# Two-step attention order with six probability slots in an eight-core transformer block

## The chip, the cores and the metric

The kernel runs as one program on the 8 cores of one Trainium2 chip. Four cores share one of the two batch entries. The metric is the device time of the slowest core, in microseconds. Engines are named as the profile names them: PE (matmul), PEld (its weight load), DVE, ACT, POOL, and SP, which only issues DMAs. PE's clock has two levels, 1.2 and 2.4 GHz; the granted clock of a stretch is given as a share of the higher one.

## The reference, cut to what matters

Tokens x are [2, 2048, 256] in float32, and four blocks are added to them one after the other, each on the layer norm of x: attention A, a feed forward, attention B, the same feed forward again.

```python
def fp4_quant_dequant(x):                     # blocks of 16 along the last dim
    scale = maximum(max(abs(xb)) / 6.0, 1e-12)
    return grid[searchsorted(mid, abs(xb / scale))] * sign(xb) * scale
def fp4_linear(x, w): return fp4_quant_dequant(x) @ fp4_quant_dequant(w).T

def attn_a(x):   # latent: 8 heads, 2 key groups of latent size 32
    scores = where(causal, q @ k.T * 128**-0.5, min)
    return softmax(scores) @ v @ wo
def attn_b(x):   # rotary: 16 heads of 16, one key head
    return softmax(where(causal, rope(q) @ rope(k).T / 4, -inf)) @ v @ Wo + bo
def ffn(x): return fp4_linear(silu(fp4_linear(x, w_gate)) * fp4_linear(x, w_up), w_down)
x = x + attn_a(layernorm(x)); x = x + ffn(layernorm(x))
x = x + attn_b(layernorm(x)); x = x + ffn(layernorm(x))
```

The softmax is exact: scores are exponentiated after the row's own maximum is subtracted, values are summed, and the sum divides the result.

## The kernel before, in words

Each phase is a block of its own: load, latent attention (A), feed forward, rotary attention (B), feed forward. A block begins on all engines when the one before has ended on all of them; the time between is that of a barrier.

**Work of an attention.** Queries are cut into 4 chunks c. Latent has 8 units (head group g, chunk c), two per chunk; rotary has 4, one per chunk. Unit u has 4(c+1) steps (u, n), one for each tile of 128 keys: 80 steps for latent, 40 for rotary. A step is 4 score banks of 128 x 512 (`scores`, L806, with the causal mask at L810 in the last four steps of a unit), 4 exponentials on ACT into one slot of `probs` (L899), 4 heads of `values` in 32-column groups of PE (L825; the profile counts 8 instructions in the latent attention), and for latent `sums`, a product with ones (L843). The scores pass through 3 PSUM banks (SCORE_BANKS), so score number i waits for the exponential of score i-3. For the units in PAIRED, POOL adds the probabilities of two neighbouring steps (L955) and one block of sums serves both.

**Row maxima.** Before the scores of a unit can be formed, its row maxima must stand in the stack of queries. They come from `pieces` (L758, mask at L764): products of up to 128 x 512 into a small ring of PSUM slots (3 latent, 4 rotary), each read by DVE with reduce_max (L1091). When all pieces of a unit are read, a `turn` follows (DVE L1101, PE L771, DVE L1106 and L1109, then two DMAs from SP, L652). There are 320 pieces in the latent and 160 in the rotary attention.

**Division.** After a unit's last sums, ACT copies them out (`keep`, `keep_sums`), SP sends them to another shape (`invert`, L659), DVE takes the reciprocal (L1151), SP sends it through memory and back (`spread`, L664 and L669), and POOL multiplies (`divide`, L961).

**Weights.** DVE quantizes the feed forward's weights in the latent block, in 12 parts: 0 to 7 are w_gu, 8 to 11 w_down (L487 to L495, L1128, L1129). PE transposes them afterwards: `turn_gu` 0 to 5 (L779, the first waits for 8 parts) and `turn_down` (L790, waits for 12 parts). DVE splits or copies the results (L1031 and L1033, L1142).

**Order.** plan(att) walks through the steps with a model of PE's and DVE's time and writes one list of operations. Every engine runs its own operations of that list in that order (L852 PE, L872 ACT, L973 POOL, L1156 DVE, L643 SP). While it walks, `take` puts a piece or another small job behind an operation when its slot is modelled free. `read_until` forces the pieces and the turn of the unit AHEAD steps ahead into the list before the next scores. Only the order reaches the chip, not the model's times.

In the plan before, a step s is laid out as 3 scores, (a sum), values of step s-1, the fourth score, (sums of s-1), with pieces wherever they fit. Weights are taken only when no projections or pieces are left.

## Time and profile before

| | us |
|---|---|
| median of 3 runs | 864.04 (854.6 to 865.0) |
| span of the profiled execution, slowest of its cores | 860.1 (cores 847.6 to 860.1) |
| PE busy | 748.6 (87%) |
| DVE busy | 622.2 (72%) |
| ACT busy | 307.6 (36%) |
| POOL busy | 304.0 (35%) |
| latent attention, from the span's start | until 421 |
| rotary attention | about 590 to 795, first score at 656.8 |

No time of its own is kept for the profiled execution, so its span stands for it; the span is 3.9 below the median of the runs. The rows are those of core 0, the slowest. A row gives the start in the span, the busy time, the engine, the line, the tiles written and read, the shapes and a count; in square brackets stands the idle time just before it and what ended it. Rows of PE overlap, since matmuls are pipelined: what one costs is the step from start to start.

### The profile page before, as it was taken

How to read it: one execution, taken by the hardware profiler on the slowest of the kernel's cores; microseconds unless marked ns; L12 is line 12 of the kernel's file. 1: busy time of each engine (PE TensorE's matmuls, PEld its weight loads, DVE VectorE, ACT ScalarE, POOL GpSimd, SP SyncE). 2: the span in 40 equal slices, each digit the busy share in tenths (PEclk: the TensorE clock that was granted, in tenths of full speed). 3: DMA queues.
4: the chain of work that ended last, by engine and by line, in shares of the span. 5: the costliest groups of instructions: out<-in, count | busy, mean ns of one | idle time of the engine just before them, and what ended most of it. 6: DMA issues, size and time to landing. Idle time of an engine off the chain costs nothing. (4 is left out here: it accounts for less than half of the span.)

```text
span 860.1 us, 11377 instructions; the slowest of 8 cores (847.6 to 860.1 us)
## 1 busy us (share of the span) xinstructions
PE 748.6 (87%) x3979; PEld 404.9 (47%) x3986; DVE 622.2 (72%) x1174; ACT 307.6 (36%) x622; POOL 304.0 (35%) x226
## 2 busy tenths in 40 slices
PE   0898999999999999969779999985867999988776
PEld 0654555545454543323467777764542232322564
DVE  0683656777878789967479999984877999800595
ACT  0112223455445455636223222221112255587121
POOL 0330014446536447300167887861330000010241
PEclk9987867999999999979889999997877999999888
DMA  8370004003000000000040000000121000010000
GB/s 238 99 169 2 2 1 106 16 14 93 15 1 14 2 14 2 1 13 2 10 147 1 0 1 1 1 1 0 44 57 31 2 14 9 6 39 1 13 7 18
DMA packets 33254, 25.89 MB, mean 30 GB/s; under 512 B 18992, under 2 KB 27568, under 8 KB 32944
## 3 DMA queue, kind: packets, MB, share of 16 engines
q1 hardware_dynamic: 32432, 23.60, 10.4%
q0 software_dynamic: 768, 1.57, 0.8%
q8 instruction: 33, 0.54, 0.3%
q14 instruction: 21, 0.17, 0.1%
HBM read 14.71 MB, written 1.41 MB: 19 GB/s over the span
## 5 line engine op out<-in xcount | busy, mean ns | idle before, releaser
L1091 DVE TENSOR_REDUCE latent_piece_max<-latent_ps_slot 128x1 f32<-128x512 f32 (+3 forms) x320 | 176.5, 602 | 60.7 <-PE latent_ps_slot L764 36.2
L899 ACT ACTIVATE latent_probs<-latent_ps_scores 128x512 f32<-128x512 f32 (+3 forms) x320 | 153.0, 538 | 186.9 <-PE latent_ps_scores L810 76.8
L955 POOL TENSOR_TENSOR latent_probs<-latent_probs 128x2048 f32<-128x2048 f32 (+2 forms) x30 | 111.0, 3700 | 155.8 <-ACT latent_probs L899 155.8
L806 PE MATMUL latent_ps_scores<-latent_q_stack,latent_k_stack 98*128 98x512 f32 (+3 forms) x320 | 122.7, 433 | 4.4 <-DMA latent_q_stack<-latent_max_part 3.2
L758 PE MATMUL latent_ps_slot<-latent_k_stack,latent_q_stack 96*128 96x512 f32 (+3 forms) x320 | 123.3, 437 | 1.5 <-DVE latent_piece_max L1091 0.6
L899 ACT ACTIVATE rotary_probs<-rotary_ps_scores 128x512 f32<-128x512 f32 (+3 forms) x160 | 77.9, 537 | 85.1 <-PE rotary_ps_scores L810 60.1
L1091 DVE TENSOR_REDUCE rotary_piece_max<-rotary_ps_slot 128x1 f32<-128x512 f32 x160 | 97.3, 675 | 7.5 <-PE rotary_ps_slot L758 4.3
L758 PEld LDWEIGHTS latent_ps_slot<-latent_k_stack,latent_q_stack 96*128 96x128 f32 x320 | 61.7, 206 | 66.3 <-issue 62.9
L806 PEld LDWEIGHTS latent_ps_scores<-latent_q_stack,latent_k_stack 98*128 98x128 f32 x320 | 63.5, 205 | 44.6 <-ACT latent_probs L899 32.4
L825 PE MATMUL latent_ps_out<-latent_probs,latent_v_tiles 128*32 128x512 f32 (+3 forms) x640 | 77.1, 555 | 0.2
L758 PE MATMUL rotary_ps_slot<-rotary_k_stack,rotary_q_stack 96*128 96x512 bf16 x160 | 61.4, 410 | 6.9 <-DVE rotary_v_tiles L1085 6.1
L806 PE MATMUL rotary_ps_scores<-rotary_q_stack,rotary_k_stack 98*128 98x512 bf16 (+3 forms) x160 | 51.7, 358 | 7.6 <-ACT rotary_probs L899 4.0
L843 PE MATMUL latent_ps_sums<-latent_probs,ones 128*32 128x512 f32 (+3 forms) x400 | 50.5, 579 | 0.7 <-ACT latent_sums L870 0.7
L1349 PE MATMUL first_f_ps_down<-w_down_T,first_f_hidden_T 128*128 128x256 f32 x192 | 47.3, 398 | 4.2 <-ACT first_f_hidden_T L1371 4.2
L961 POOL TENSOR_TENSOR rotary_out<-rotary_out,rotary_inverse 128x512 f32<-128x512 f32 x3 | 3.8, 1267 | 124.6 <-DMA rotary_inverse<-rotary_inverse 124.6
L1277 POOL TENSOR_TENSOR first_f_source<-first_f_gate,first_f_up 128x320 f32<-128x320 f32 (+1 forms) x32 | 44.3, 1398 | 9.5 <-ACT first_f_up L1366 9.2
L1349 PEld LDWEIGHTS first_f_ps_down<-w_down_T,first_f_hidden_T 128*128 128x128 f32 x192 | 36.3, 196 | 13.7 <-ACT first_f_hidden_T L1371 9.2
L1312 PE MATMUL first_f_ps_gate_up<-w_gate_up_T_high,first_f_x_high 128*128 128x512 f32 (+1 forms) x96 | 41.5, 433 | 1.4 <-ACT first_f_x_high L1360 1.4
L758 PEld LDWEIGHTS rotary_ps_slot<-rotary_k_stack,rotary_q_stack 96*128 96x128 bf16 x160 | 15.4, 102 | 56.8 <-issue 52.3
L825 PE MATMUL rotary_ps_out<-rotary_probs,rotary_v_tiles 128*32 128x512 f32 (+3 forms) x320 | 37.9, 547 | 0.6 <-ACT rotary_probs L899 0.4
L1312 PE MATMUL first_f_ps_gate_up<-w_gate_up_T_low,first_f_x_high 128*128 128x512 f32 (+1 forms) x96 | 37.0, 386 | 0.0
L1290 POOL TENSOR_TENSOR first_f_quantized<-first_f_work,first_f_scale 128x256 f32<-128x256 f32 (+1 forms) x32 | 32.3, 1008 | 11.5 <-DVE first_f_work L1453 10.4
(202 smaller groups left out, 1153.5 us busy)
## 6 DMA issues: line engine op xcount, KB each, us to landing
latent_q_stack<-latent_q_part SPq DMA_DIRECT2D x48, 128.0 KB, 3.1
x_tok<-in_x SPq DMA_DIRECT2D x4, 512.0 KB, 9.0
latent_inverse<-latent_inverse SPq DMA_DIRECT2D x28, 64.0 KB, 2.0
latent_k_stack<-latent_k_part POOLq DMA_DIRECT2D x24, 64.0 KB, 3.0
rotary_q_stack<-rotary_q SPq DMA_DIRECT2D x24, 64.0 KB, 2.8
raw_gu<-in_w_gu SPq DMA_DIRECT2D x1, 1408.0 KB, 13.0
latent_probs<-in_wqT_a SPq DMA_DIRECT2D x1, 1024.0 KB, 9.8
latent_probs<-in_wo_a SPq DMA_DIRECT2D x1, 1024.0 KB, 12.2
```

The source lines that it names most:

```text
L758: last = nc.tensor.matmul(out[:, 0:w], stacks.q[0:MROW, u % att.ring, row * P:(row + 1) * P], stacks.k[0:MROW, g % att.kv_groups, c * CH:c ...
L806: last = nc.tensor.matmul(out[:, :, off:], stacks.k[:, g % att.kv_groups, n * P:(n + 1) * P], att.heads_of(stacks.q[:, u % att.ring, bank ...
L825: last = nc.tensor.matmul(att.heads_of(ps_o[32 * h:32 * h + 32, :], off), stacks.v[:, n, vg:vg + 32], att.heads_of(probs[:, s % att.probs_ ...
L843: last = nc.tensor.matmul(ps_n[32 * h:32 * h + 32, off:CH], kept["ones"][:], probs[:, step_number[u, first] % att.probs_slots, h, off:CH], ...
L899: nc.scalar.activation(att.heads_of(probs[:, s % att.probs_slots, bank], off), att.heads_of(ps_s[number % SCORE_BANKS][:], off), ACT.Exp, ...
L955: nc.gpsimd.tensor_tensor(both, both, more, ALU.add).then_inc(pair_added, 1)
L961: nc.gpsimd.tensor_tensor(o_t[:, u], o_t[:, u], inverse[u % 2][:], ALU.mult).then_inc(divided, 1)
L1091: nc.vector.reduce_max(piece_max[:, u, row, c:c + 1], filled(op)[:, 0:w], AX_X).then_inc(slot_read, 1)
L1277: nc.gpsimd.tensor_tensor(source[:, D + lo:D + hi], gate[b][:, lo:hi], up[b][:, lo:hi], ALU.mult).then_inc(hidden_ready, 1)
L1290: nc.gpsimd.tensor_tensor(by_block(quantized[1 - b][:, lo:hi]), by_block(work[b][:, lo:hi]), spread_blocks(scale[1 - b][:, lo // BLOCK:hi ...
L1312: nc.tensor.matmul(ps_gu[:, span], x_high[b][:, c, :], w[:, c, span], start=c == 0 and w is w_high, stop=False)
L1349: last = nc.tensor.matmul(ps_y[:, 0:D], hidden_t[b][:, c, :], w_down[:, c, :], start=c == 0, stop=c == HB - 1)
```

## The change

The plan is written anew. It now walks in pairs of steps: all 8 scores of two steps, each followed by at most one piece (or more while the model waits for a bank), then the values of the two steps before them, then the sums that became ready (a pair's sums one round later), and then as many pieces as the model finds slots for. AHEAD is 4 steps instead of 1. Unit 7 is paired too, all but its last two steps: 7 more adds on POOL, 7 fewer blocks of sums. `probs` of the latent attention has 6 slots instead of 4. The quantization is split in 9 single operations per part, each taken when the model finds DVE idle, also while pieces are left; `turn_gu` is only taken once the fourth chunk is in the stack. `q_part` moved into the memory of the transposed weights; the quantization has its own two buffers. ACT's `keep` has a place of its own in the list.

```diff
-AHEAD = 1
+AHEAD = 4
-PAIRED = range(1, 7)
+PAIRED = range(1, 8)
+QUANTIZE_NS = (440, 160, 290, 470, 230, 230, 470, 470, 470)
...
-        return self.sums_apart and u in PAIRED and (u < len(self.units) - 1 or n < self.units[u][1] * CHUNK_TILES)
+        return self.sums_apart and u in PAIRED and (u < len(self.units) - 1 or n < (self.units[u][1] + 1) * CHUNK_TILES - 2)
...
-LATENT = Attention("latent", 8, 32, F32R, 2, [(0, 0), (1, 0), (0, 1)], 2, 32, 128 ** -0.5, T, 3, 4, 2, 120.0)
+LATENT = Attention("latent", 8, 32, F32R, 2, [(0, 0), (1, 0), (0, 1)], 2, 32, 128 ** -0.5, T, 3, 6, 2, 120.0)
...
-    column, read_column, read_fixed = 0.42, 1.04, 70.0
-    to_pe, to_dve, stack_time = 150.0, 200.0, 12000.0 if att is LATENT else 14000.0
+    column, read_column, read_fixed = 0.43, 1.04, 60.0
+    to_pe, to_dve, stack_time = 150.0, 250.0, 12000.0 if att is LATENT else 14000.0
+    exp_fixed, exp_column, to_act, switch = 70.0, 0.8, 250.0, 90.0
...
-            weights += [("quantize", n) for n in range(first, first + parts)] + turns
+            weights += [("quantize", n, k) for n in range(first, first + parts) for k in range(len(QUANTIZE_NS))] + turns
...
+            if len(in_stacks) < CHUNKS:
+                return None
+            return max(free, read + to_pe, in_stacks[CHUNKS - 1])
         return read if kind in ("norm", "normalize", "quantize") else free
...
-        options = [jobs for jobs in (projections, reading, weights) if jobs and due(jobs[0]) is not None]
-        if weights in options and (projections or reading):
-            options.remove(weights)
+        options = [jobs for jobs in (projections, reading) if jobs and due(jobs[0]) is not None]
...
+        if weights and due(weights[0]) is not None and (read <= now + 200 if weights[0][0] == "quantize" else due(weights[0]) <= now):
+            issue(weights.pop(0))
+            return True
...
-    def add_sums(u, n):
-
-        work(("sums", u, n), 4 * att.cols(u, n // 2 * 2 if att.paired(u, n) else n) * column + 60)
+    def score(s, bank):
+        nonlocal now, act
+        number = len(exp_done)
+        free = exp_done[number - SCORE_BANKS] + to_pe if number >= SCORE_BANKS else 0
+        while free > now + 100 and take(False):
+            pass
+        now = max(now, free) + att.cols(*steps[s]) * column + 15
+        act = max(act, now + to_act) + exp_fixed + exp_column * att.cols(*steps[s])
+        exp_done.append(act)
+        add(("scores", *steps[s], bank))
+        settle()
+        take(False)
+
+    def values(s):
+        nonlocal now
+        now = max(now, exp_done[GH * s + GH - 1] + to_pe) + 4 * att.cols(*steps[s]) * column
+        add(("values", *steps[s]))
+        u, n = steps[s]
+        if n % 2 and att.paired(u, n):
...
+    def add_sums(s):
+        nonlocal now
+        u, n = steps[s]
+        now += 4 * att.cols(u, n // 2 * 2 if att.paired(u, n) else n) * column
+        add(("sums", u, n))
...
-    pairs = []
-    for s in range(len(steps) + 3):
+    waiting = []
+    for s in range(0, len(steps) + 4, 2):
 
         read_until(steps[min(s + AHEAD, len(steps) - 1)][0])
         if s < len(steps):
-            for bank in range(SCORE_BANKS):
-                score(s, bank)
-            if att.paired(*steps[s]) and s % 2:
-                order.append(("pair", *steps[s]))
-                pairs.append(s)
-        if pairs and s >= pairs[0] + 3:
-            add_sums(*steps[pairs.pop(0)])
-        if 1 <= s <= len(steps):
-            u, n = steps[s - 1]
-            work(("values", u, n), 4 * att.cols(u, n) * column + 60)
-        if s < len(steps):
-
-            for bank in range(SCORE_BANKS, GH):
-                score(s, bank)
-        if 1 <= s <= len(steps):
-            if att.sums_apart and not att.paired(u, n):
-                while pairs:
-                    add_sums(*steps[pairs.pop(0)])
-                add_sums(u, n)
-            elif not att.sums_apart and (s == len(steps) or steps[s][0] != u):
-                divide(u, 5000)
+            for of in (s, s + 1):
+                for bank in range(GH):
+                    score(of, bank)
+        before = s - 2
+        if before >= 0:
+            now += switch
+            ready, waiting = waiting, []
+            if before < len(steps):
+                for of in (before, before + 1):
+                    values(of)
+                    if att.sums_apart:
+                        if not att.paired(*steps[of]):
+                            ready.append(of)
+                        elif of % 2:
+                            waiting.append(of)
+            for of in sorted(ready):
+                add_sums(of)
+            now += switch
+            settle()
+            while take(False):
+                pass
     while weights:
-        take(True)
-    return order + [entry[1] for entry in late]
+        issue(weights.pop(0))
+    return order + [entry[1] for entry in sorted(late, key=lambda entry: entry[0])]
...
-            q_part = [sb(f"q_part{i}", [P, att.buffers, DC, CH], F32R) for i in range(2)]
+            q_part = [kept[w][:].rearrange("p c n -> p (c n)")[:, 0:att.buffers * DC * CH].rearrange("p (b m n) -> p b m n", b=att.buffers, m=DC)
+                      for w in ("w_high", "w_low")]
...
-            work, bits = (part[:, 0].rearrange("p m n -> p (m n)")[:, 0:PART].bitcast(F32) for part in q_part)
+            work, bits = sb("quant_work", [P, PART]), sb("quant_bits", [P, PART])
...
-                        if n == 0 and bank == GH - 1 and u >= 1:
-                            keep(u - 1)
+                    elif op[0] == "keep":
+                        keep(op[1])
...
                 def quantize_weights(op):
-                    n = op[1]
-                    dve.wait_ge(raw.ffn_loaded, 32)
-                    if n == 0:
-
-                        for c in range(CHUNKS):
...
+                    _, n, k = op
                     src = weight_parts[n]
-                    link(quantize(nc, link, src, work, bits, peak[:], scale[:], quotient[:]))
-                    link(nc.vector.tensor_tensor(work, work, bits, ALU.subtract))
-                    nc.vector.tensor_tensor(by_block(src), by_block(work), spread_blocks(scale[:]), ALU.mult).then_inc(settled, 1)
-                    dve.wait_ge(settled, n + 1)
+                    if k == 0:
+                        dve.wait_ge(raw.ffn_loaded, 32)
+                        if n >= 1:
+
+                            dve.wait_ge(settled, n)
+                        ins = nc.vector.tensor_reduce(peak[:], by_block(src), AX_X, ALU.max, apply_absolute_value=True)
...
+                        ins = nc.vector.tensor_tensor(work[:], work[:], bits[:], ALU.subtract)
+                    if k == 8:
+                        nc.vector.tensor_tensor(by_block(src), by_block(work[:]), spread_blocks(scale[:]), ALU.mult).then_inc(settled, 1)
+                    else:
+                        linked[0] += 1
+                        ins.then_inc(quant_step, 1)
 
                 def keep_gu(op):
                     c, first = divmod(op[1], -(-GU_TILES // GH))
                     lo, hi = first * GH * P, min(GU_TILES, (first + 1) * GH) * P
+                    if op[1] == 0:
+
+                        for other in range(CHUNKS):
+                            dve.wait_ge(stacked[other], 16 * n_stacks)
                     split(kept["w_high"][:, c, lo:hi], kept["w_low"][:, c, lo:hi], filled(op)[:, 0:hi - lo])
```

**Place 1, PE in the middle of the latent attention.** L806 (now L835) are scores, L758 (L787) pieces, L825 (L854) values, L843 (L872) sums. Before:

```order
L806 MATMUL latent_ps_scores<-latent_q_stack,latent_k_stack 128x512
L758 MATMUL latent_ps_slot<-latent_k_stack,latent_q_stack 128x512 x2
L806 MATMUL latent_ps_scores<-latent_q_stack,latent_k_stack 128x512
L758 MATMUL latent_ps_slot<-latent_k_stack,latent_q_stack 128x512
L806 MATMUL latent_ps_scores<-latent_q_stack,latent_k_stack 128x512
L758 MATMUL latent_ps_slot<-latent_k_stack,latent_q_stack 128x512
L806 MATMUL latent_ps_scores<-latent_q_stack,latent_k_stack 128x512
L825 MATMUL latent_ps_out<-latent_probs,latent_v_tiles 32x512 x4
L758 MATMUL latent_ps_slot<-latent_k_stack,latent_q_stack 128x512 x3
L806 MATMUL latent_ps_scores<-latent_q_stack,latent_k_stack 128x512 x2
L758 MATMUL latent_ps_slot<-latent_k_stack,latent_q_stack 128x512
L806 MATMUL latent_ps_scores<-latent_q_stack,latent_k_stack 128x512 x2
```

After the change:

```order
L835 MATMUL latent_ps_scores<-latent_q_stack,latent_k_stack 128x512 x2
L787 MATMUL latent_ps_slot<-latent_k_stack,latent_q_stack 128x512
L835 MATMUL latent_ps_scores<-latent_q_stack,latent_k_stack 128x512
L787 MATMUL latent_ps_slot<-latent_k_stack,latent_q_stack 128x512
L835 MATMUL latent_ps_scores<-latent_q_stack,latent_k_stack 128x512
L787 MATMUL latent_ps_slot<-latent_k_stack,latent_q_stack 128x512
L835 MATMUL latent_ps_scores<-latent_q_stack,latent_k_stack 128x512
L787 MATMUL latent_ps_slot<-latent_k_stack,latent_q_stack 128x512
L835 MATMUL latent_ps_scores<-latent_q_stack,latent_k_stack 128x512
L854 MATMUL latent_ps_out<-latent_probs,latent_v_tiles 32x512 x8
L872 MATMUL latent_ps_sums<-latent_probs,ones 32x512 x4
L787 MATMUL latent_ps_slot<-latent_k_stack,latent_q_stack 128x512 x3
```

Eight scores now stand together with one piece behind every one or two of them, and values and sums of two steps follow as one block (x8 and x4); before, one block of values stood between the third and the fourth score of every step.

**Place 2, PE at the end of the latent attention.** L790 (now L819) and L779 (L808) are the transposes of w_down and w_gu; L613 (L642) is the branch that ends the block. Before, with two more rows (values and sums) until the branch:

```order
L790 MATMUL latent_ps_slot<-ident,raw_down 128x128 x2
L790 MATMUL latent_ps_slot<-ident,raw_down 64x128 x2
L806 MATMUL latent_ps_scores<-latent_q_stack,latent_k_stack 128x128
L810 MATMUL latent_ps_scores<-future_k,ident 128x128
L806 MATMUL latent_ps_scores<-latent_q_stack,latent_k_stack 128x128
L810 MATMUL latent_ps_scores<-future_k,ident 128x128
L806 MATMUL latent_ps_scores<-latent_q_stack,latent_k_stack 128x128
L810 MATMUL latent_ps_scores<-future_k,ident 128x128
L825 MATMUL latent_ps_out<-latent_probs,latent_v_tiles 32x256 x4
L806 MATMUL latent_ps_scores<-latent_q_stack,latent_k_stack 128x128
L810 MATMUL latent_ps_scores<-future_k,ident 128x128
L843 MATMUL latent_ps_sums<-latent_probs,ones 32x256 x4
```

After the change:

```order
L808 MATMUL latent_ps_slot<-ident,raw_gu 128x128 x4
L854 MATMUL latent_ps_out<-latent_probs,latent_v_tiles 32x256 x4
L854 MATMUL latent_ps_out<-latent_probs,latent_v_tiles 32x128 x4
L872 MATMUL latent_ps_sums<-latent_probs,ones 32x512 x4
L872 MATMUL latent_ps_sums<-latent_probs,ones 32x256 x4
L872 MATMUL latent_ps_sums<-latent_probs,ones 32x128 x4
L808 MATMUL latent_ps_slot<-ident,raw_gu 128x128 x7
L819 MATMUL latent_ps_slot<-ident,raw_down 128x128 x10
L819 MATMUL latent_ps_slot<-ident,raw_down 64x128 x2
L642 UNCONDITIONAL_BRANCH
```

On DVE the operations between, of the same place after the change (the split of `turn_gu` 5, then the first part of w_down):

```order
L1056 CAST w_gate_up_T_high<-latent_ps_slot 128x512
L1058 TENSOR_TENSOR w_gate_up_T_low<-latent_ps_slot,w_gate_up_T_high 128x512
L1056 CAST w_gate_up_T_high<-latent_ps_slot 128x384
L1058 TENSOR_TENSOR w_gate_up_T_low<-latent_ps_slot,w_gate_up_T_high 128x384
L1147 TENSOR_REDUCE latent_quant_peak<-raw_down 128x22
L1151 TENSOR_SCALAR latent_quant_scale<-latent_quant_peak 128x22
L1153 RECIPROCAL latent_quant_quotient<-latent_quant_scale 128x22
L1155 TENSOR_TENSOR latent_quant_work<-raw_down,latent_quant_quotient 128x352
```

Before, all transposes of weights stood ahead of the last scores. Now `turn_gu` 4 and 5 (x7), the quantization of all four parts of w_down (36 operations on DVE) and all of `turn_down` stand behind the last sums.

**Place 3, DVE in unit 3.** L1091 (now L1116) reads a piece, L1101, L1106 and L1109 (L1126, L1131 and L1134) belong to a turn, L1151 (L1193) is the reciprocal of unit 2's sums. Before:

```order
L1101 TENSOR_REDUCE latent_row_max<-latent_piece_max 128x16
L1106 CAST latent_max_part<-latent_ps_slot 16x128
L1109 TENSOR_TENSOR latent_max_part<-latent_ps_slot,latent_max_part 16x128
L1091 TENSOR_REDUCE latent_piece_max<-latent_ps_slot 128x1 x32
L1151 RECIPROCAL latent_inverse_sq<-latent_sums_sq 128x16
L1091 TENSOR_REDUCE latent_piece_max<-latent_ps_slot 128x1 x16
L1101 TENSOR_REDUCE latent_row_max<-latent_piece_max 128x16
L1106 CAST latent_max_part<-latent_ps_slot 16x128
L1109 TENSOR_TENSOR latent_max_part<-latent_ps_slot,latent_max_part 16x128
```

After the change:

```order
L1116 TENSOR_REDUCE latent_piece_max<-latent_ps_slot 128x1 x41
L1126 TENSOR_REDUCE latent_row_max<-latent_piece_max 128x16
L1131 CAST latent_max_part<-latent_ps_slot 16x128
L1134 TENSOR_TENSOR latent_max_part<-latent_ps_slot,latent_max_part 16x128
L1193 RECIPROCAL latent_inverse_sq<-latent_sums_sq 128x16
L1116 TENSOR_REDUCE latent_piece_max<-latent_ps_slot 128x1 x42
L1193 RECIPROCAL latent_inverse_sq<-latent_sums_sq 128x16
```

The reciprocal stood 32 reads behind turn 4; now it stands directly behind it, ahead of 42 reads.

## Rows read from the trace of the kernel before

**Rows 1.** windows of core 0: busy us of PE, PEld, DVE, ACT, POOL; clock, DMA
```profile
200.00:300.00 100.00, 100.00 (x616) 48.56 (x608) 76.94 (x143) 48.75 (x103) 52.87 (x22) 1.00 0.11 27
...
110.00:120.00 10.00, 10.00 (x43) 5.30 (x42) 4.47 (x9) 4.03 (x8) 1.02 (x1) 0.50 0.01 1
370.00:380.00 10.00, 3.33 (x13) 1.24 (x13) 7.78 (x18) 0.60 (x1) 0.00 (x0) 0.59 0.04 11
...
720.00:730.00 10.00, 9.96 (x45) 2.06 (x44) 10.00 (x19) 5.95 (x10) 0.00 (x0) 1.00 0.02 5
```

**Rows 2.** PE in order of time, one piece and one score side by side
```profile
233.61 0.40 PE L758 MATMUL latent_ps_slot<-latent_k_stack,latent_q_stack 96*128 96x512 f32 x1
233.85 0.40 PE L806 MATMUL latent_ps_scores<-latent_q_stack,latent_k_stack 98*128 98x512 f32 x1
```

**Rows 3.** PE, unit 7 with only scores, values and sums
```profile
396.02 0.96 PE L806 MATMUL latent_ps_scores<-latent_q_stack,latent_k_stack 98*128 98x512 f32 x3
396.91 1.06 PE L825 MATMUL latent_ps_out<-latent_probs,latent_v_tiles 128*32 128x512 f32 x8
397.91 0.51 PE L806 MATMUL latent_ps_scores<-latent_q_stack,latent_k_stack 98*128 98x512 f32 x1
...
399.34 0.96 PE L806 MATMUL latent_ps_scores<-latent_q_stack,latent_k_stack 98*128 98x512 f32 x3
```

**Rows 4.** PE, the last values and sums of the latent attention
```profile
419.24 0.41 PE L825 MATMUL latent_ps_out<-latent_probs,latent_v_tiles 128*32 128x128 f32 x8
419.46 0.40 PE L843 MATMUL latent_ps_sums<-latent_probs,ones 128*32 128x128 f32 x8
```

**Rows 5.** PE, first score of unit 2; last of step (6,11) and first of (6,12) together
```profile
135.69 0.78 PE L806 MATMUL latent_ps_scores<-latent_q_stack,latent_k_stack 98*128 98x512 f32 x1
...
340.81 0.73 PE L806 MATMUL latent_ps_scores<-latent_q_stack,latent_k_stack 98*128 98x512 f32 x2
```

**Rows 6.** ACT, the exponentials of the rotary attention, from the page (section 5)
```profile
L899 ACT ACTIVATE rotary_probs<-rotary_ps_scores 128x512 f32<-128x512 f32 (+3 forms) x160 | 77.9, 537 | 85.1 <-PE rotary_ps_scores L810 60.1
```

**Rows 7.** PE, one step in the tail of the rotary attention
```profile
780.47 0.82 PE L806 MATMUL rotary_ps_scores<-rotary_q_stack,rotary_k_stack 98*128 98x512 bf16 x3
781.55 0.39 PE L806 MATMUL rotary_ps_scores<-rotary_q_stack,rotary_k_stack 98*128 98x512 bf16 x1 [0.26 <-ACT rotary_probs L899]
...
782.87 0.82 PE L806 MATMUL rotary_ps_scores<-rotary_q_stack,rotary_k_stack 98*128 98x512 bf16 x3
```

**Rows 8.** DVE, thirteen reads of pieces
```profile
123.24 7.33 DVE L1091 TENSOR_REDUCE latent_piece_max<-latent_ps_slot 128x1 f32<-128x512 f32 x13 [1.27 <-PE latent_ps_slot L758]
```

**Rows 9.** all engines at the end of the latent block: sums come back to DVE
```profile
421.06 2.49 SPq L1240 DMA_DIRECT2D first_f_sums_sq<-latent_sums  x4
...
424.72 0.25 DVE L1393 RECIPROCAL first_f_inverse_sq<-first_f_sums_sq 128x16 f32<-128x16 f32 x1 [0.90 <-DMA first_f_sums_sq<-latent_sums]
```

**Rows 10.** PE, the first score of the latent attention
```profile
74.86 0.79 PE L806 MATMUL latent_ps_scores<-latent_q_stack,latent_k_stack 98*128 98x512 f32 x1 [3.19 <-DMA latent_q_stack<-latent_max_part]
```

**Rows 11.** DVE, the starts of two neighbouring parts of w_down
```profile
394.07 0.51 DVE L487 TENSOR_REDUCE latent_quant_peak<-raw_down 128x22 f32<-128x352 f32 x1
...
398.14 0.52 DVE L487 TENSOR_REDUCE latent_quant_peak<-raw_down 128x22 f32<-128x352 f32 x1
```

**Rows 12.** DVE, parts 0 and 3 of the quantization, and one slow operation
```profile
326.05 0.52 DVE L487 TENSOR_REDUCE latent_quant_peak<-raw_gu 128x22 f32<-128x352 f32 x1
329.41 4.72 DVE L494 TENSOR_SCALAR latent_q_part<-latent_q_part 128x352 f32<-128x352 f32 x1
...
356.24 0.52 DVE L487 TENSOR_REDUCE latent_quant_peak<-raw_gu 128x22 f32<-128x352 f32 x1
```

**Rows 13.** POOL, the pair add beside that operation
```profile
329.36 4.57 POOL L955 TENSOR_TENSOR latent_probs<-latent_probs 128x2048 f32<-128x2048 f32 x1 [0.75 <-ACT latent_probs L899]
```

**Rows 14.** PE, the first transposes of w_gu
```profile
376.67 1.11 PE L779 MATMUL latent_ps_slot<-ident,raw_gu 128*128 128x128 f32 x4 [7.01 <-DVE raw_gu L1129]
```

**Rows 15.** PE, the first score of the rotary attention
```profile
656.78 0.61 PE L806 MATMUL rotary_ps_scores<-rotary_q_stack,rotary_k_stack 98*128 98x512 bf16 x1 [2.99 <-DMA rotary_q_stack<-rotary_max_part]
```

62 lines of the change are left out of this document (35 added, 27 removed).

## The prediction

> **What bounds the kernel now.** I read the windows first. Between 200 and 300 us PE is busy all the time at full clock, while DVE, ACT and POOL have room [rows 1]. So in the middle of the latent attention every nanosecond less on PE counts, and one more on DVE, only as long as DVE keeps its quarter of room. From 720 to 730, in the rotary attention, DVE is busy without a gap and PE nearly so [rows 1]: there DVE's reads set the pace. PE in order of time gives the prices: a 512-column score or piece costs 233.85 - 233.61 = 0.24 us [rows 2]; a block of values 397.91 - 396.91 = 1.00, and three scores before it 396.91 - 396.02 = 0.89, which is 3 x 0.24 + 0.17 for going over to the 32-column products [rows 3]. Two blocks of these that follow each other directly cost less: 0.22 for 128 columns, so 0.88 for 512 [rows 4]. Entry and exit of such a group together come to 0.17 + 0.12 = **0.29 us**. A step of unit 7 takes 399.34 - 396.02 = 3.32 [rows 3].
>
> The Trainium skill ("TensorEngine Tiling (Array Packing)", Key Properties) says that a change of the tiling mode drains TensorE. By that rule grouping must gain; with no switch cost at all the first term below would be 0 instead of -15. The trace agrees with the rule, with the 0.29 above.
>
> **A. Steady stretch, from the first score of unit 2 (135.69) to the first of step (6,12), which is the second in the row at 340.81, at 341.1 [rows 5].** 52 steps in 26 pairs. Two groups of values or sums less per pair: 52 x 0.29 = -15. Against it:
> - Eight scores now stand nearly alone, and score i waits for exponential i-3. An exponential is 0.54 us [rows 6] and the eighth score starts 3.24 after the first: in the rotary tail the fourth starts 781.55 - 780.47 = 1.08 after the first [rows 7], four more follow at 0.54. With its own 0.24 the phase lasts at least 3.48. Scores with at most 5 pieces take 13 x 0.245 = 3.19 or less; that is so in 14 of the 26 groups: +4 (0 if the pieces behind the bank waits fill them, 8 if the waits are longer).
> - AHEAD = 4 forces 16 pieces together ahead of turn 4 and of turn 6. A read takes 7.33 / 13 = 0.56 [rows 8], with its wait 0.58; 16 reads and a turn take 10.7, PE needs 5.0 for its part: 2 x 5.7 = +11 (0 if DVE comes early).
> - On DVE the reciprocal of unit 2 now stands directly behind turn 4 (place 3), ahead of 42 reads. It needs the sums that SP sends, and SP has just issued turn 4's DMAs. Such a transfer and reciprocal took 424.72 - 421.06 = 3.7 in the next block [rows 9]. With 1.2 for the last sums to be kept, PE, three slots ahead, stands still for +4 (0 to 5).
> - 13 more pieces are already done by the first score of unit 2: -3.
>
> Sum of A: about **+1**.
>
> **B. Up to the first score of unit 2.** Before: 135.7, with a wait of 3.19 before the first score [rows 10] and half clock from 110 to 120 [rows 1]. After: the pieces of units 0 and 1 are all forced before the first score, which comes at about 90 instead of 74.9; the work on PE is the same less the grouped switches. At full clock this stretch would end at 122, with the clock as low as before at 136. I take 129, since nothing in the trace says at which point of a denser order the clock falls: **-5** (-14 to 0).
>
> **C. From step (6,12) to the feed forward.** Before: 421.1 - 341.1 = 80.0. After, step by step:
> - Ten groups. A full pair: 3.48 for the scores, then two blocks of values and the pair's sums, 1.00 + 0.88 + 0.88 + 0.22 for the way back = 2.98: 6.46, against 2 x 3.32. Less for the diagonal steps: 63 in all. The seven sums that pairing saves are in this.
> - `turn_gu` 0 to 3 on PE, 1.6; the last pair's add and copies, 2.
> - `turn_gu` 0 waits for 8 parts. A part takes 398.14 - 394.07 = 4.07 with POOL idle [rows 11]. Beside the adds it was 356.24 - 326.05 = 30.2 for three, 10 each [rows 12]: a tensor_scalar of 128x352 took 4.72 while POOL's add took 4.57 [rows 12, 13]. Unit 7 has such adds now, where it had none. Of the parts, some five are done in the 50 us until PE gets to `turn_gu` 0, three are left when the adds stop: 3 x 4.07 + 2 = 14 of standing still. Before, PE stood 7.01 here [rows 14], and the clock was 0.59 around it [rows 1]; twice the idle time will cost clock again, 2.5.
> - Behind the last sums (place 2): `turn_gu` 4 and 5 with DVE's splits 3.2, four parts of w_down 4 x 4.07 = 16.3, `turn_down` with copies 3.3, branch and barrier 0.8: 23.6 with nothing beside it. This stood under the scores before.
>
> 63 + 1.6 + 2 + 14 + 2.5 + 23.6 = 106.7 against 80.0: **+27**.
>
> The Trainium skill ("GPSIMD Engine Reference", Key points) says that GpSimd shares its SBUF interfaces with VectorE, with contention when a DVE operation is in a two-port mode or reads two SBUF inputs. By that rule the parts under the adds stay slow wherever they are put; without it all 8 parts are done in 33 us and the stall of 14 is gone, and the sum is 14 to 16 lower. The trace agrees for the 4.72 and shows the reduce unaffected, at 0.52 [rows 12].
>
> **D. Rotary.** More pieces lie ahead of the first score, so that the wait of 2.99 before it [rows 15] falls together with DVE's reads, -3.4 with the second turn's. In the tail a pair took 2 x (782.87 - 780.47) = 4.80 [rows 7]; now 3.48 + 2 x 0.98 = 5.44, since values no longer cover the bank waits. And 20 steps instead of 18 lie behind the last turn, 50.9 us instead of 42.1: +8.8. Together **+5** (-3 to +9). ACT is busy half of the middle, not its bound.
>
> Sum: 1 - 5 + 27 + 5 = +28 on the profiled 860.1, 888. The median of the runs lies 3.9 above that span: **891 us**.
>
> **What costs nothing.** 7 more adds at 4.6 us lie on POOL, which is busy half the time [rows 1]; their cover is the round that the sums are now later. Without it, see the third rival. Two more probability slots only free ACT. `q_part` in the memory of the weights makes `turn_gu` wait for the stacks, which stood long before.
>
> **Rivals.**
> 1. *VectorE keeps pace* (the other side). Parts are taken as single operations in DVE's gaps from turn 5 on; if the gaps are real, all 8 parts are settled when PE reaches `turn_gu` 0 and neither forced run makes PE wait. For it: DVE has 23% room [rows 1]. Against: 10 us a part beside adds. Then 11 + 4 + 14 + 2.5 = 31.5 go: 859.5, below the median before; it decides at a stall under 1 us at `turn_gu` 0. It becomes faster by over 2% only if B also comes out at its low end, 850, or the rotary tail loses nothing. 14%.
> 2. *The clock stays high* in front and after the stalls: B at -14 and 2.5 less, with some of D: 879. For it: a denser PE. Against: the clock fell while PE was busy for 10.00 of 10 us [rows 1]. 17%.
> 3. *The adds come late.* The division of unit 6 stands among unit 7's adds and waits for an inverse that a late DVE makes; the sums wait behind it: +10, 901. 13%.
> 4. *The edit does less than it says*: if the three PSUM banks and ring slots, not the order, set every wait, the pairs take what two steps took before, 15 is not gained and 8.8 not lost: 897. Within 13% of the forecast's own spread, no chance apart.
>
> **Numbers.** Forecast 50% (880 to 898), rivals 14, 17 and 13%, unnamed 6%. The range, 864 to 904, leaves out rival 1 and the ends. A measurement of this kernel tells about 2% from no change, so "same" is 847 to 881. Faster: 0.05 from rival 1, 0.02 unnamed. Same: 0.09 from rival 1, 0.13 from rival 2, 0.05 from the forecast's low end, 0.02 unnamed. The rest, 0.64, is slower.
>
> **What the profile will show.** Right: values x16 and sums x8 in one row on PE; PE idle behind the last sums for some 20 us in which DVE runs w_down; a wait of over 8 us before the first row of `turn_gu`; a wait of some 4 us for the slot that the reciprocal of unit 2 holds up; 5.4 per pair in the rotary tail. Wrong: the next block's first operation less than 10 us behind the last sums, or an unbroken stretch on PE from (6,12) to the last sums. I would be wrong too if a steady pair (now 7.9 on average) fell below 7.3.

## The result: 893.5 us, 3.8% slower

The changed kernel takes 893.5 us (median of 4 runs, 892.8 to 895.0) against 862.9 for the kernel before. The ratio is 1.038, with a 95% interval of 1.033 to 1.043. The forecast was 891 us, with a range of 864 to 904. The chip has disturbed runs, in which the cores of one die are slower whatever the kernel; they are left out of all ratios and times of runs here.

The head of the page of the kernel after, and one row of its section 5 (busy us and mean ns, then idle time before the group and what ended it):

```profile
span 891.0 us, 11285 instructions; the slowest of 8 cores (883.5 to 891.0 us)
PE 753.4 (85%) x3930; PEld 419.7 (47%) x3930; DVE 635.2 (71%) x1174; ACT 305.8 (34%) x622; POOL 334.7 (38%) x233
...
PEclk9997669969997899997689999998876999999889
...
L980 POOL TENSOR_TENSOR latent_probs<-latent_probs 128x2048 f32<-128x2048 f32 (+2 forms) x37 | 142.5, 3852 | 172.5 <-PE latent_ps_out L854 167.8
```

PE is busy 753.4 us instead of 748.6, though it does less; PEclk has five slices at 6, where it had one before. The adds on POOL are 37 instead of 30.

For the comparison by stretch I take the four stretches of the prediction from each core and give the median over the 8 cores of one profiled execution. All numbers are differences of starts in the traces.

| stretch | before | after | difference | forecast |
|---|---|---|---|---|
| up to the first score of unit 2 | 126.5 | 133.1 | +6.6 | -5 |
| from there to step (6,12) | 205.6 | 211.3 | +5.7 | +1 |
| from there to the feed forward | 80.0 | 101.4 | +21.4 | +27 |
| from there to the end | 439.2 | 442.6 | +3.4 | +5 |
| granted clock in the first three | 0.89, 0.99, 0.94 | 0.83, 0.92, 0.81 | | |

The median core's span grows from 851.6 to 888.2. The slowest core's grows by 30.9 (860.1 to 891.0), close to the forecast 28, partly by chance: core 0 of before, on which the sum was made, had the slow kind of front (135.7; cores 3 and 4 are alike), while the other five cores reached unit 2 at 122.8 to 126.6. After the change all eight reach it at 131.9 to 135.9.

**The end of the latent block.** PE in order of time, core 7 after, as [rows 14] and [rows 4] of before:

```profile
397.55 1.07 PE L872 MATMUL latent_ps_sums<-latent_probs,ones 128*32 128x512 f32 x8 [2.00 <-POOL latent_probs L980]
...
409.86 1.12 PE L808 MATMUL latent_ps_slot<-ident,raw_gu 128*128 128x128 f32 x4 [8.56 <-DVE raw_gu L1165]
...
423.24 1.72 PE L872 MATMUL latent_ps_sums<-latent_probs,ones 128*32 128x512 f32 x24 [0.84 <-POOL latent_probs L980]
424.88 0.98 PE L808 MATMUL latent_ps_slot<-ident,raw_gu 128*128 128x128 f32 x7
444.52 2.82 PE L819 MATMUL latent_ps_slot<-ident,raw_down 128*128 128x128 f32 x12 [18.65 <-DVE raw_down L1165]
```

PE waits 2.00 and 0.84 for pair adds, 8.56 for the eighth part, and 18.65 with nothing left but `turn_down`. The feed forward begins where [rows 9] showed 421.06:

```profile
448.41 1.75 SPq L1282 DMA_DIRECT2D first_f_sums_sq<-latent_sums  x3
```

DVE and POOL in the same stretch, as [rows 12, 13]:

```profile
352.89 3.78 DVE L1151 TENSOR_SCALAR latent_quant_scale<-latent_quant_peak 128x22 f32<-128x22 f32 x1
...
363.25 0.52 DVE L1147 TENSOR_REDUCE latent_quant_peak<-raw_gu 128x22 f32<-128x352 f32 x1
...
367.75 0.52 DVE L1147 TENSOR_REDUCE latent_quant_peak<-raw_gu 128x22 f32<-128x352 f32 x1
...
374.40 4.73 POOL L980 TENSOR_TENSOR latent_probs<-latent_probs 128x2048 f32<-128x2048 f32 x1 [1.40 <-PE latent_ps_out L854]
374.74 4.77 DVE L1163 TENSOR_TENSOR latent_quant_work<-latent_quant_work,latent_quant_bits 128x352 f32<-128x352 f32 x1
```

The part between 363.25 and 367.75, with no full add beside it, takes 4.5; the next one runs until 380.17, 12.4, since two of its operations stand beside adds and take 4.54 and 4.77. It is not always the same operation that is slow: here it is a tensor_tensor of two float32 tiles, at 352.89 a tensor_scalar of 128x22, which takes 0.18 elsewhere.

**The forced run ahead of turn 4.** DVE, PE and SP in order of time, and below them windows of the same core (columns as in [rows 1]):

```profile
175.70 9.31 DVE L1116 TENSOR_REDUCE latent_piece_max<-latent_ps_slot 128x1 f32<-128x384 f32 x16 [1.82 <-PE latent_ps_slot L793]
...
191.36 0.25 DVE L1193 RECIPROCAL latent_inverse_sq<-latent_sums_sq 128x16 f32<-128x16 f32 x1 [4.83 <-DMA latent_sums_sq<-latent_sums]
```

```profile
185.30 0.61 PE L800 MATMUL latent_ps_slot<-ident,latent_row_max 128*16 128x128 f32 x2 [1.02 <-DVE latent_row_max L1126]
...
192.31 0.77 PE L787 MATMUL latent_ps_slot<-latent_k_stack,latent_q_stack 96*128 96x512 f32 x1 [2.26 <-DVE latent_piece_max L1116]
```

```profile
186.56 1.17 SPq L681 DMA_DIRECT2D latent_q_stack<-latent_max_part  x2
187.77 2.42 SPq L688 DMA_DIRECT2D latent_sums_sq<-latent_sums  x4
```

```profile
170.00:180.00 10.00, 9.47 (x49) 4.39 (x48) 8.18 (x16) 4.33 (x9) 4.54 (x1) 1.00 0.00 0
180.00:190.00 10.00, 8.60 (x24) 4.17 (x23) 5.77 (x12) 1.79 (x3) 0.00 (x0) 0.57 0.01 2
190.00:200.00 10.00, 7.74 (x37) 3.13 (x37) 3.97 (x7) 2.56 (x5) 2.65 (x2) 0.58 0.11 29
...
280.00:290.00 10.00, 8.84 (x25) 4.51 (x24) 7.38 (x14) 2.17 (x4) 0.00 (x0) 0.51 0.02 3
```

Sixteen reads in 9.31 us, then turn 4, then the reciprocal 4.83 later, for which SP issued the transfer only behind turn 4's. PE stands still for 1.02 and 2.26. The windows show what I had not priced: the granted clock falls to the lower level (0.50) while DVE sets PE's pace, and comes back only ten microseconds later or more. The two windows that hold this stretch read 0.57 and 0.58, and in the second PE runs scores and values, much of it at half speed. The same happens at turn 6.

### The profile page after: what moved, and what is told of

It reads as the page before. It is cut to its first block and busy times, and to the rows that moved or that the text cites. A ratio compares the mean times of both kernels' runs of the same rounds, so it can differ in the third digit from the quotient of the medians.

```text
span 891.0 us, 11285 instructions; the slowest of 8 cores (883.5 to 891.0 us)
## 1 busy us (share of the span) xinstructions
PE 753.4 (85%) x3930; PEld 419.7 (47%) x3930; DVE 635.2 (71%) x1174; ACT 305.8 (34%) x622; POOL 334.7 (38%) x233
## 5 line engine op out<-in xcount | busy, mean ns | idle before, releaser
L1116 DVE TENSOR_REDUCE latent_piece_max<-latent_ps_slot 128x1 f32<-128x512 f32 (+3 forms) x320 | 175.6, 602 | 76.7 <-PE latent_ps_slot L787 47.4
L928 ACT ACTIVATE latent_probs<-latent_ps_scores 128x512 f32<-128x512 f32 (+3 forms) x320 | 149.3, 547 | 183.6 <-PE latent_ps_scores L839 126.3
L980 POOL TENSOR_TENSOR latent_probs<-latent_probs 128x2048 f32<-128x2048 f32 (+2 forms) x37 | 142.5, 3852 | 172.5 <-PE latent_ps_out L854 167.8
L787 PE MATMUL latent_ps_slot<-latent_k_stack,latent_q_stack 96*128 96x512 f32 (+3 forms) x320 | 137.4, 470 | 5.5 <-DVE latent_piece_max L1116 2.9
L835 PE MATMUL latent_ps_scores<-latent_q_stack,latent_k_stack 98*128 98x512 f32 (+3 forms) x320 | 128.5, 439 | 1.5 <-ACT latent_probs L928 1.4
L1116 DVE TENSOR_REDUCE rotary_piece_max<-rotary_ps_slot 128x1 f32<-128x512 f32 x160 | 97.5, 678 | 5.9 <-PE rotary_ps_slot L787 3.7
L787 PEld LDWEIGHTS latent_ps_slot<-latent_k_stack,latent_q_stack 96*128 96x128 f32 x320 | 69.0, 221 | 45.3 <-issue 41.1
L835 PEld LDWEIGHTS latent_ps_scores<-latent_q_stack,latent_k_stack 98*128 98x128 f32 x320 | 66.4, 210 | 31.8 <-ACT latent_probs L928 18.9
L854 PE MATMUL latent_ps_out<-latent_probs,latent_v_tiles 128*32 128x512 f32 (+3 forms) x640 | 74.0, 584 | 0.0
L787 PE MATMUL rotary_ps_slot<-rotary_k_stack,rotary_q_stack 96*128 96x512 bf16 x160 | 64.8, 421 | 2.6 <-DVE rotary_v_tiles L1110 1.8
L835 PE MATMUL rotary_ps_scores<-rotary_q_stack,rotary_k_stack 98*128 98x512 bf16 (+3 forms) x160 | 55.2, 367 | 5.2 <-ACT rotary_probs L928 1.8
L872 PE MATMUL latent_ps_sums<-latent_probs,ones 128*32 128x512 f32 (+3 forms) x344 | 40.6, 554 | 2.8 <-POOL latent_probs L980 2.8
L787 PEld LDWEIGHTS rotary_ps_slot<-rotary_k_stack,rotary_q_stack 96*128 96x128 bf16 x160 | 16.0, 103 | 50.6 <-issue 45.3
L1402 ACT ACTIVATE first_f_x_high<-first_f_ps_x_turned 128x256 fp32r<-128x256 f32 x16 | 6.1, 384 | 82.2 <-PE first_f_ps_x_turned L1345 82.2
```

The costliest lines, as they stand in the source:

```text
L787: last = nc.tensor.matmul(out[:, 0:w], stacks.q[0:MROW, u % att.ring, row * P:(row + 1) * P], stacks.k[0:MROW, g % att.kv_groups, c * CH:c ...
L835: last = nc.tensor.matmul(out[:, :, off:], stacks.k[:, g % att.kv_groups, n * P:(n + 1) * P], att.heads_of(stacks.q[:, u % att.ring, bank ...
L854: last = nc.tensor.matmul(att.heads_of(ps_o[32 * h:32 * h + 32, :], off), stacks.v[:, n, vg:vg + 32], att.heads_of(probs[:, s % att.probs_ ...
L872: last = nc.tensor.matmul(ps_n[32 * h:32 * h + 32, off:CH], kept["ones"][:], probs[:, step_number[u, first] % att.probs_slots, h, off:CH], ...
L928: nc.scalar.activation(att.heads_of(probs[:, s % att.probs_slots, bank], off), att.heads_of(ps_s[number % SCORE_BANKS][:], off), ACT.Exp, ...
L980: nc.gpsimd.tensor_tensor(both, both, more, ALU.add).then_inc(pair_added, 1)
```

## The experiments

The differences are against the changed kernel (893.5) for e1 to e8 and against the kernel before for e9 to e12. The changed kernel was not run again beside e1 to e8; the ratios are to runs of the kernel before on the chip of the run. The four stretches are those of the table above, in its order, each from one profiled execution.

| run | runs, us | ratio to before | stretches | clock in the first three |
|---|---|---|---|---|
| e1 invert in the run | 892.6, 894.1 | 1.040 (1.027 to 1.053) | 133.8, 208.2, 101.2, 442.9 | 0.83, 0.93, 0.84 |
| e2 pieces between | 881.3, 894.4 | 1.034 (1.011 to 1.056) | 139.3, 203.8, 89.2, 445.9 | 0.80, 0.98, 0.87 |
| e3 unit 7 unpaired | 888.0 to 897.0, median 888.3 | 1.037 (1.026 to 1.047) | 134.1, 211.5, 94.2, 442.5 | 0.83, 0.92, 0.89 |
| e4 weights early | 891.5 to 898.5 | 1.042 (1.025 to 1.058) | 134.4, 211.6, 100.1, 443.5 | 0.83, 0.92, 0.83 |
| e5 rotary old | 891.9 to 900.4, median 892.6 | 1.036 (1.026 to 1.047) | 134.1, 211.3, 103.1, 440.7 | 0.83, 0.92, 0.79 |
| e6 weights early, unpaired | 871.7 to 874.6 | 1.011 (1.003 to 1.020) | 135.0, 211.3, 84.6, 435.5 | 0.84, 0.92, 0.92 |
| e7 all latent edits | 877.9 to 878.7 | 1.017 (1.009 to 1.025) | 131.6, 203.9, 91.8, 446.1 | 0.86, 0.98, 0.89 |
| e8 the same, rotary old | 869.4 to 872.3 | 1.008 (1.004 to 1.012) | 131.9, 203.3, 92.6, 437.9 | 0.85, 0.98, 0.88 |
| e9 before, transposes late | 853.4 to 856.5 | 0.993 (0.990 to 0.996) | 124.5, 205.9, 71.4, 439.7 | 0.90, 0.99, 1.00 |
| e10 before, adjacent | 853.7 to 862.0, median 860.1 | 0.998 (0.995 to 1.000) | 131.2, 205.9, 77.4, 440.9 | 0.87, 0.97, 0.96 |
| e11 both | 855.8 to 868.6, median 858.0 | 1.000 (0.996 to 1.004) | 125.5, 205.9, 73.6, 440.6 | 0.91, 0.97, 0.98 |
| e12 before, AHEAD = 4 | 880.1, 880.5 | none given | 135.8, 212.2, 83.2, 434.9 | 0.84, 0.97, 0.94 |

The theory after the result: (1) the tail is lost to the order of the weights, and to adds that slow DVE's parts; (2) the front and the middle are lost to runs of pieces in which DVE paces PE, by the clock more than by the waits; (3) grouping gains what the prediction says. The rivals stand with each run.

**e1: the reciprocal may move into the run.**

```diff
         while reading and reading[0][1] <= u:
+            settle()
             take(True)
```

> The changed plan, except that operations that are due for SP, the reciprocal and POOL may also be placed between forced pieces; by this only the reciprocal of unit 2's sums and its two transfers move, from behind turn 4 to the front of the forced run of 16 pieces. In the changed kernel PE stood 2.26 us behind that reciprocal, at half clock. Theory (the reciprocal behind turn 4's transfers is a cost of its own): 3 to 5 us less than the change, about 889.5. Rival (the 16 reads on DVE set this stretch whatever stands behind them): within 1 us of 893.5. If the reciprocal now waits for the transfer inside the run, 1 to 3 us more.

DVE of core 4, the reads around the reciprocal:

```profile
173.94 6.14 DVE L1117 TENSOR_REDUCE latent_piece_max<-latent_ps_slot 128x1 f32<-128x384 f32 x11 [1.83 <-PE latent_ps_slot L794]
179.99 0.24 DVE L1194 RECIPROCAL latent_inverse_sq<-latent_sums_sq 128x16 f32<-128x16 f32 x1
```

It no longer waits, and the middle falls from 211.3 to 208.2: -3.1, as the theory said for this stall. Of the whole time nothing of it is seen (892.6 and 894.1); two runs can't tell 3 us, so the time is open. The stretch alone shows the gain.

**e2: pieces also between a pair's values and its sums.**

```diff
+            while reading and take(False):
+                pass
             for of in sorted(ready):
                 add_sums(of)
```

> The changed plan, but pieces may also be placed between a pair's values and its sums. By its order the forced runs of 16 and 13 shrink to 6 and 6, and the quantization begins a unit earlier; part of w_down still lies behind the last sums. Theory (DVE starves during the block of values and sums, since only three slots are filled ahead of it, and so the pieces pile up in forced runs, in which PE waits and the clock falls): the two stretches at half clock near 180 to 198 and 280 to 295 us go, 15 to 20 us, against 20 more changes of the tiling at 0.29 (+6); two more parts of the tail come off: about 870, range 864 to 878. Rival (grouping is what gains, and each split costs more than it gives): 893 to 900.

Windows of core 5, the stretches that had the low clock:

```profile
180.00:190.00 10.00, 8.97 (x64) 4.07 (x56) 7.02 (x13) 4.72 (x9) 4.79 (x2) 1.00 0.02 4
190.00:200.00 10.00, 9.90 (x75) 5.58 (x71) 7.73 (x16) 2.31 (x8) 8.51 (x9) 1.00 0.31 76
280.00:290.00 10.00, 10.00 (x65) 5.19 (x64) 8.13 (x15) 4.63 (x11) 6.72 (x3) 1.00 0.00 1
```

The low clock of the middle is gone: 0.98 instead of 0.92, and the middle takes 203.8, 7.5 less. The change has 26 groups of 32-column products there, this run 51 (counted on PE in the traces). 25 x 0.29 = 7.3 are paid for splitting, so the runs of pieces had cost some 15, if 0.29 holds. The front got worse (139.3, clock 0.80), which I had not expected. The tail is 12 shorter, since the parts are listed a unit earlier. The theory's 870 was missed: 881.3 and 894.4. The 894.4 is the profiled execution, and cores 6 and 7 alone make it (892.6 and 887.2, the others 870.8 to 879.1): they reached unit 2 at 145.7 and 146.9 and took 211.9 for the middle, core 6 with a clock of 0.71 from 130 to 210 us, where core 0 had 0.93. So the 881.3 tells more of the order than the 894.4.

**e3: unit 7 unpaired (PAIRED = range(1, 7)).**

> The changed kernel with unit 7 unpaired as before: no adds on POOL there, 7 more blocks of sums. Theory (the adds slow the quantization, and PE's 8.56 us in front of the first transpose come from that): the parts take 4.1 instead of about 8 us, the wait in front of the first transpose goes as well as 2.0 and 0.8 at the sums, -10, against 7 x 0.88 = +6: 889, range 885 to 892. The 19 us behind the last sums stay. Rival (parts are late because the plan lists them late): 899.

888.3, and the tail 94.2, 7.2 less, of which 23.5 stand behind the last sums as in the change. Without the adds the parts are done in time, and 7 more blocks of sums cost less than the adds did. By the stretch, pairing unit 7 was a loss of 7 us in this order; the ratios, 1.037 here and 1.038 for the change, can't tell it.

**e4: the weights listed as early as DVE can take them.**

```diff
+        weights.sort(key=lambda job: job[0] != "quantize")
...
-            ... else due(weights[0]) <= now):
+            ... else due(weights[0]) <= now + 1500):
...
         add(("scores", *steps[s], bank))
         settle()
         take(False)
+        while weights and not projections and not reading and weights[0][0] == "quantize" and read <= now + 4000:
+            issue(weights.pop(0))
```

The modelled times of a part's operations are raised to 4.08 us in sum.

> The changed kernel with unit 7 paired, but all 12 parts of the quantization listed as soon as the last piece is read, and all transposes ahead of the last scores; nothing stands behind the last sums. Theory (a part beside the adds takes 8 to 10 us): PE reaches the first transpose with 5 or 6 parts undone and stands there for 20 to 25 us, at the end of which the clock is low; in all 887, range 882 to 893. Rival (contention is small, the 20 us behind the last sums are a matter of order alone): PE waits less than 5 us, 868, range 864 to 873.

893.1 with nothing behind the last sums (0.9 instead of 23.5). All but 1.3 of the 22.6 came back in front of them. PE, POOL and DVE of core 4:

```profile
411.85 1.93 PE L875 MATMUL latent_ps_sums<-latent_probs,ones 128*32 128x512 f32 x8 [12.71 <-POOL latent_probs L983]
...
428.61 1.09 PE L811 MATMUL latent_ps_slot<-ident,raw_gu 128*128 128x128 f32 x4 [11.00 <-DVE w_gate_up_T_low L1061]
```

```profile
385.18 4.55 POOL L983 TENSOR_TENSOR latent_probs<-latent_probs 128x2048 f32<-128x2048 f32 x1 [2.61 <-PE latent_ps_out L857]
405.96 1.26 POOL L989 TENSOR_TENSOR latent_out<-latent_out,latent_inverse 128x512 f32<-128x512 f32 x1 [16.22 <-issue]
407.30 9.27 POOL L983 TENSOR_TENSOR latent_probs<-latent_probs 128x2048 f32<-128x2048 f32 x2
```

```profile
352.62 0.52 DVE L1150 TENSOR_REDUCE latent_quant_peak<-raw_gu 128x22 f32<-128x352 f32 x1
...
363.55 0.52 DVE L1150 TENSOR_REDUCE latent_quant_peak<-raw_gu 128x22 f32<-128x352 f32 x1
...
393.19 0.52 DVE L1150 TENSOR_REDUCE latent_quant_peak<-raw_gu 128x22 f32<-128x352 f32 x1
...
397.35 0.52 DVE L1150 TENSOR_REDUCE latent_quant_peak<-raw_gu 128x22 f32<-128x352 f32 x1
...
400.77 0.24 DVE L1196 RECIPROCAL latent_inverse_sq<-latent_sums_sq 128x16 f32<-128x16 f32 x1
```

Two causes can be told apart. Beside the adds a part took 363.55 - 352.62 = 10.9, without them 397.35 - 393.19 = 4.2. And the third rival of the prediction came true: unit 6's reciprocal, listed inside the last part of w_gu, runs at 400.8, POOL's division waits for it until 405.96, two adds stand behind the division, and PE waits 12.71 for their sums. The 11.00 in front of the fourth transpose is my edit's own: it lists the parts of w_down ahead of the first splits. The expectation had 20 to 25 of waiting in one place; it was 23.7 in two places.

**e5: the old order of the rotary attention.** plan() of the kernel before is used for the rotary attention, with `keep` put where ACT had it.

> The changed kernel with the order of the rotary attention as before; the latent attention is the changed one. Theory (the new order costs little in the rotary attention: pieces moved ahead of the first score, dearer pairs in the tail): the stretches of before come back, 235.9 to the first rotary score instead of 251.2, 100.4 to unit 3 instead of 87.2, 35.2 and 3.4 instead of 36.7 and 4.2 behind it; 3.8 less in sum, 889.7. Rival (the 8.8 of the rotary tail stand alone, with nothing gained in front): 885.

From the start of the feed forward to the end 440.7 instead of 442.6: -1.9, with 100.4 and 35.2 in the stretches of units 0 to 2 and 3 as before. The time, 892.6, does not tell it from 893.5. The rotary order costs 2 to 4 us, not 8.8 alone.

**e6: e4's edits with unit 7 unpaired.**

> The kernel with weights early, with unit 7 unpaired in addition: no adds there, so that a part takes 4.1. Theory (contention between the adds and DVE set the tail): 12 parts are done soon after PE reaches the first transpose, PE waits some 5 us, nothing stands behind the last sums: the feed forward starts 20 to 24 us earlier than in the change, 871, range 867 to 876. Rival (DVE is too slow for 12 parts in this stretch even alone): within 3 of 888.

873.7, and the tail 84.6 against 100.1 in e4, though seven blocks of sums were added (7 x 0.88 = 6.2). So the adds of unit 7, with the division among them, cost 15.5 + 6.2 = some 22 us in that order. PE of core 4:

```profile
395.46 0.60 PE L811 MATMUL latent_ps_slot<-ident,raw_gu 128*128 128x128 f32 x4
...
407.13 1.09 PE L811 MATMUL latent_ps_slot<-ident,raw_gu 128*128 128x128 f32 x4 [9.56 <-DVE w_gate_up_T_low L1061]
```

No wait in front of the first transpose, 9.56 in front of the fourth, again by the order of parts and splits in my edit. Of the 19 us between e4 and e6 the tail is 15.5. From the feed forward on e6 took 435.5 where e4 took 443.5, which its edit does not touch; what makes this is open, and without it the 871 would have been missed by more.

**e7 and e8: all edits of the latent order, and these with the old rotary order.** AHEAD is 2 in both.

> Pieces also between values and sums, operations that are due also between forced pieces, AHEAD of 2 steps, unit 7 unpaired, weights early: all edits of the latent order together. Theory (the costs are separate and add): 6 less in front (16 pieces instead of 32 ahead of the first score), 12 less in the steady stretch, 22 in the tail: 853, range 846 to 860. Rival (the front is slow by its clock, whatever AHEAD is, and part of the steady gain is lost in waits for DVE in the tail): 862 to 868.

> The kernel before it, with the rotary order of the kernel before the change. Theory: 3.8 less than that one, about 849, and below the kernel before (855 to 865). Rival as there, less 3.8: 859 to 864.

878.1 and 870.4: the rivals were nearer, and e7 was slower even than they said. The middle is 203.9, 1.7 less than before the change; the front 131.6 with a clock of 0.86; the tail 91.8, because PE stands 14.65 in front of the fourth transpose of w_gu:

```profile
389.06 1.09 PE L814 MATMUL latent_ps_slot<-ident,raw_gu 128*128 128x128 f32 x4 [14.65 <-DVE w_gate_up_T_low L1064]
```

The gains do not add: what the middle wins, the tail's wait for DVE takes, since the parts begin under unit 6's adds. e7 and e8 differ by 8 us, more than the 2 to 4 of e5: the edits made the new rotary order worse too (446.1 against 437.9 from the feed forward on). AHEAD = 2 need not be the cause: e2, with AHEAD = 4 and pieces between values and sums, has 445.9 there. None of the two beats the kernel before.

**e9: the kernel before, with the transposes listed later.**

```diff
+        weights.sort(key=lambda job: job[0] != "quantize")
-            ... "quantize": (0, 3300), ...
+            ... "quantize": (0, 3700), ...
```

> The kernel before, with all 12 parts of the quantization listed ahead of the transposes (and 3700 as a part's modelled time), so that the first transpose of w_gu stands behind step (7,11) instead of (7,4). Theory (PE's 7 us in front of the first transpose and the half clock behind them are the price of an order that asks for the parts too early): the stretch from (6,12) to the feed forward goes from 80.0 to 70 to 73 us, all else the same; 8 less than before, ratio 0.991. Rival (DVE sets this stretch, since 12 parts, splits and copies must be done in it): 80, ratio 1.00.

854.7 (median of five runs), ratio 0.993, interval 0.990 to 0.996: faster than both kernels, though by less than 2%. The tail takes 71.4 instead of 80.0. Where [rows 14] showed a wait of 7.01 and [rows 1] a clock of 0.59, PE of core 4 now has its first transpose without a wait, and from step (6,12) to the last sums the window reads:

```profile
382.24 0.66 PE L780 MATMUL latent_ps_slot<-ident,raw_gu 128*128 128x128 f32 x4
...
329.20:397.50 68.30, 66.83 (x464) 24.87 (x463) 56.62 (x108) 40.26 (x84) 11.09 (x4) 1.00 0.02 5
```

**e10 and e11: a pair's sums and the values behind them made adjacent in the kernel before, alone and with e9's edit.** In plan(), `work` takes no pieces behind the sums of a pair.

> The kernel before, with no piece between a pair's sums and the values behind them: 52 instead of 73 groups of 32-column products between the first score of unit 2 and step (6,12). Theory (each group costs 0.29 us): that stretch goes from 205.6 to 199.5. Rival 1 (what is grouped is lost again, since DVE gets its pieces in larger lumps and PE waits for it): 204 to 208. Rival 2 (the price of a switch is less than 0.29 in the middle): 202 to 204. The plan also lists the weights later, which may take up to 8 us from the tail.

> Both edits in the kernel before; the first transpose stands behind (7,13). Theory: 199.5 in the middle, 70 to 76 in the tail: 851, ratio 0.985. Rivals: the middle as in e10's, and 80 in the tail.

The middle stays at 205.9 in both. The plans have 52 instead of 73 groups there, 21 x 0.29 = 6.1 that do not show: rival 1. Windows of e10's core 4 show where they went:

```profile
180.00:190.00 10.00, 8.21 (x51) 4.68 (x50) 7.79 (x16) 2.36 (x7) 4.73 (x2) 0.91 0.00 0
190.00:200.00 10.00, 9.88 (x44) 5.22 (x43) 4.80 (x9) 3.32 (x9) 4.25 (x7) 0.57 0.58 143
```

Around turn 4 PE waits for DVE again, and the clock falls to 0.57 behind it. Over the middle PE idles some 2 us more than before (206.3 - 203.6 = 2.7 against 0.6 on this core), and the clock is 0.97 instead of 0.99, about 4 us of 206 (an estimate, 0.02 x 206). By these estimates the two make up the 6.1; that the price of a group is less than 0.29 (rival 2) is made unlikely by them, not ruled out. e11 is slower than e9 alone.

**e12: the kernel before with AHEAD = 4.**

> The kernel before with AHEAD = 4 alone. Its order then has the change's 32 pieces ahead of the first score and 13 ahead of unit 1, but with one-step groups the pieces of the middle stay spread: no forced run there is longer than 6. Theory (the clock falls in forced runs in which DVE sets PE's pace, whatever the order around them): the first score of unit 2 comes at 132 to 134 instead of 126.4, with a granted clock of 0.84 to 0.86 up to there; the middle stays at 205.6 with 0.99, against 211.2 and 0.92 in the change; the rotary attention has its 48 pieces ahead of the first score, +2; in sum +8, about 870. Rival (the two-step groups, not the runs of pieces, bring the low clock in front): the front stays at 126 to 128, and the sum within 3 of before.

The front is near the theory: 135.8 with a clock of 0.84, in one-step groups. Six cores reach unit 2 at 135.2 to 141.4, two at 128.7 and 129.6. Windows of core 1 (before, then with AHEAD = 4):

```profile
110.00:120.00 10.00, 9.80 (x51) 5.50 (x47) 9.10 (x17) 2.03 (x5) 3.46 (x1) 0.87 0.01 2
120.00:130.00 10.00, 8.99 (x40) 4.92 (x39) 5.54 (x13) 1.11 (x4) 0.34 (x1) 0.50 0.17 44
```

```profile
110.00:120.00 10.00, 8.82 (x39) 4.38 (x38) 6.36 (x13) 2.43 (x5) 0.00 (x0) 0.55 0.01 2
120.00:130.00 10.00, 10.00 (x41) 5.05 (x41) 3.54 (x7) 4.06 (x9) 3.06 (x1) 0.50 0.02 2
130.00:140.00 10.00, 10.00 (x42) 5.71 (x42) 4.53 (x9) 1.46 (x5) 4.19 (x8) 0.50 0.29 73
```

The middle was missed: 212.2 instead of 205.6, with a clock of 0.97, though no run there is longer than 6 pieces. By the same estimate 4 of the 6.6 are clock, and PE idles 212.1 - 209.0 = 3.1 on core 1 instead of 0.6, which makes the rest; the place is turn 4 once more. But 13 pieces fewer stand in this middle (81 instead of 68 are done before the first score of unit 2, counted in the traces), 3 us at 0.24 each, so that some 3 us of loss have no name. On the two cores with the faster front the middle took 207.7 and 207.8; on the others part of the low clock is that of the front, which lasts beyond the first score of unit 2 (the window from 130 to 140). So AHEAD = 4 brings a later unit 2 on all cores with the old groups, of which the moved pieces are some 3 us, and a part of the loss in the middle. The kernel before took 857.6 and 861.6 on the same chip. Only two runs stand behind the 880; the stretches are better founded.

## Why the prediction was right or wrong

**The sum and the mechanism of the tail: right in the main.** +21.4 against +27. Behind the last sums stood 23.5 (forecast 23.6), made of the steps named. The wait in front of `turn_gu` 0 was 8.56, not 14: four parts took 7.8 to 12.4 us, near the 10 of the forecast, but six were done when PE came at 401, not five. Its 5 us are most of the difference. e3, e4 and e6 bear the contention out: DVE's parts take 4.1 to 4.5 without adds and 7.8 to 12.4 beside them.

The Trainium skill ("GPSIMD Engine Reference", Key points) names two-port modes and operations with two SBUF inputs as those that contend with GpSimd. The rows agree for the tensor_tensor of 4.77, which reads two SBUF tiles and stood still beside an add, and for the reduces, which stayed at 0.52 throughout. The tensor_scalar of 3.78 has one input; by that rule it would be in a two-port mode, which no row shows.

**A, the middle: one term missing.** Step by step:
- Grouping, -15: the traces have 73 groups before and 26 after, so it should be 47 x 0.29 = -13.6. It stood inside a stretch that became slower; e2 (+7.3 for 25 groups, with a middle still shorter) is consistent with 0.29 and does not prove it, and e10's 6.1 are there only if its idle time and its clock are set against them. This term is consistent, not shown.
- The forced runs, +11 by waits: the sign was right and the mechanism half. In the whole middle PE idles 211.3 - 204.7 = 6.6 instead of 0.6, so +6 with the reciprocal's in it. This is too little for the waits, since PE is shown as busy for most of a run that it does not set: 16 pieces took the 9.31 of DVE's reads, where the prediction reckoned 5.0 for PE. The clock, 0.92 for 0.99, is the term that I left out: 0.08 x 211 - 0.01 x 205 = 15 us, an estimate from the windows, and too much, since it counts low clock while PE waited for DVE.
- The reciprocal behind turn 4, +4: e1 took 3.1 back.
- Balance: -13.6 + 6 + 15 = +7 against +5.7 measured, with nothing left to tell the small terms (bank waits +4, pieces done ahead -3) apart. How the loss divides into waits and clock is not shown; that the runs cost some 15 in all is what e2 gives, again with 0.29 for a group.

The Trainium skill's rule on tiling modes ("TensorEngine Tiling (Array Packing)", Key Properties), that a change of the mode drains TensorE, spoke for a gain by grouping. The middle became 5.7 slower with 47 groups fewer, so the waits and the low clock took more than grouping saved; no run here measures the drain alone in the middle.

**B, the front: wrong in sign.** The step that failed is taking 129, between 122 and 136, because the clock's fall could not be placed. After the change it was 133.1 on the median core, +6.6 instead of -5 (on the slowest cores 135.9 for 135.7), and no core came near the 122 of full clock. The clock of the front is that of the slow cores of before (0.83 and 0.84), now on all eight. Besides, the prediction takes -3 in A for 13 pieces done ahead, but reckons the work in front as the same: 3 us at 0.24 each are missing in B, and more where the clock is low (a step of values moves the other way, some 1 us). Two stretches of low clock stand where the last of the 32 forced pieces ahead of the first score and the 19 ahead of unit 1 are read, with DVE busy for most of the time. Windows of core 7:

```profile
80.00:90.00 10.00, 9.00 (x33) 5.69 (x34) 8.23 (x18) 0.00 (x0) 0.00 (x0) 0.50 0.01 2
110.00:120.00 10.00, 8.64 (x26) 4.38 (x26) 9.14 (x18) 0.00 (x0) 0.00 (x0) 0.65 0.00 0
```

What brings the first of them is not shown. The same window of e12 (core 1; the old groups, with the 32 pieces) and of e7 (core 4; two-step groups, with 16 pieces ahead of the first score as in the kernel before):

```profile
80.00:90.00 10.00, 8.53 (x38) 5.06 (x37) 8.44 (x18) 2.58 (x5) 0.00 (x0) 0.86 0.01 2
80.00:90.00 10.00, 10.00 (x39) 6.96 (x39) 3.99 (x11) 4.35 (x8) 0.00 (x0) 0.50 0.00 0
```

e12 has the slow front with its low clock in another place, and e7 has the low clock of the change without the 32 pieces; all its cores reach unit 2 at 130.3 to 133.0. So AHEAD = 4 slows the front by itself, but so does something in the order of e7 (AHEAD = 2, 7 pieces moved ahead of unit 2), and how much each gives in the change is open. The rival "the clock stays high" had the sign the wrong way round.

**D, rotary: right in size.** +3.4 against +5. The tail of the rotary attention, as [rows 7]:

```profile
806.35 0.82 PE L835 MATMUL rotary_ps_scores<-rotary_q_stack,rotary_k_stack 98*128 98x512 bf16 x3
807.43 2.35 PE L835 MATMUL rotary_ps_scores<-rotary_q_stack,rotary_k_stack 98*128 98x512 bf16 x5 [0.26 <-ACT rotary_probs L928]
...
811.57 0.82 PE L835 MATMUL rotary_ps_scores<-rotary_q_stack,rotary_k_stack 98*128 98x512 bf16 x3
```

A pair takes 811.57 - 806.35 = 5.22, forecast 5.44, before 4.80. Behind turn 3 there are 20 steps in 49.8 us, forecast 50.9.

**The rivals.** "VectorE keeps pace" fell: PE waited 8.56 at `turn_gu` 0. "The adds come late" did not cost its 10 in the change (2.00 and 0.84), but came in full in e4. That the prediction hit the time to 3 us rests on errors that offset each other: the tail came out 6 less and the rotary term 2 less, front and middle 16 more on the median core. On the slowest core, on which the sum was made, front and middle came out 10 more, half of it in the front, so that the rest cancelled: part of the hit is luck.

## What to carry to other kernels

When a planner moves work, price a run in which a slower engine paces TensorE twice: by the waits, and by the clock that the profile shows during and after it, since the work behind pays for it. Where DVE work is split finely into gaps, check what POOL does in those gaps, and list nothing that has work behind it behind the last product of a block. And the cheapest edit here was none of the change's: listing a wait later, where DVE has the answer ready, gave 0.7%.

## What the hardware showed unexpectedly

- In the runs ahead of turns 4 and 6 the granted clock falls to the lower level (windows of 0.51 to 0.58) while PE takes one piece for each read of DVE, with PE still shown as busy 8.6 to 9.5 of 10 us. It can stay there through 20 us of full PE work behind such a run: 120 to 140 us of e12's core 1 read 10.00 busy at 0.50. Why it stays is open.
- Cores of one execution differ: before the change three cores reached unit 2 at 134 to 136 us and five at 123 to 127, with clocks of 0.84 and 0.88 to 0.91. After it all eight were alike. In e9 to e11, whose front is all but that of the kernel before, three, five and two cores were of the slow kind, so that the median of one execution moves by itself by several us (124.5 to 131.2). What sorts them is open.
- An add of 128x2048 on POOL holds up a DVE operation of 128x22 for 3.78 us, which takes 0.18 alone.
